# Moving one VectorE scaling per chunk from inside the chunk's first group to the border before it

**Trace summary.** One profiled execution on the slowest core, in us unless ns is written; L12 is line 12 of the kernel. 1 busy time (PEld: TensorE's weight loads), 2 busy tenths in 40 slices (PEclk: granted clock), 3 DMA queues, 4 the chain that ended last, 5 costly groups with the idle time before them and its releaser, 6 DMA issues. The chain is left out here.

```text
span 3876.7 us, 62196 instructions
## 1 busy us (share of the span) xinstructions
PE 2793.7 (72%) x14781; PEld 1869.5 (48%) x14781; DVE 2978.9 (77%) x8260; ACT 1776.5 (46%) x6751; POOL 2447.0 (63%) x2343
## 2 busy tenths in 40 slices
PE   3786777757777754777777547777758587888787
PEld 3564444424544533444454434554434355555555
DVE  8887888857677676677767748888885788888887
ACT  0432233314334343666667424434424366666665
POOL 0774777067777735777776467777741766666632
PEclk9898999956666676666666766666668699999999
DMA  2221111044444433555555144444422777777742
GB/s 70 63 75 51 30 54 41 18 120 139 133 137 138 132 55 99 150 143 148 149 143 134 25 126 137 137 135 140 137 38 102 239 216 213 203 207 209 213 100 77
DMA packets 229356, 472.71 MB, mean 122 GB/s; under 512 B 67882, under 2 KB 119710, under 8 KB 228798
## 3 DMA queue, kind: packets, MB, share of 16 engines
q0 software_dynamic: 116096, 315.14, 31.0%
q1 hardware_dynamic: 112924, 153.66, 12.5%
HBM read 440.49 MB, written 28.11 MB: 121 GB/s over the span
## 5 line engine op out<-in xcount | busy, mean ns | idle before, releaser
L1425 POOL DMA_INDIRECT rows.4<-feats,by_dst_other.1 x464 | 501.0, 1080 | 247.8 <-issue 201.2
L1425 POOL DMA_INDIRECT rows.1<-feats,by_dst_other.1 x464 | 464.3, 1001 | 241.7 <-issue 131.9
L1425 POOL DMA_INDIRECT rows.2<-feats,by_dst_other.1 x464 | 462.5, 997 | 164.6 <-issue 130.4
L392 POOL DMA_INDIRECT by_src_records<-k_rec.1,r_idx.1 x416 | 452.1, 1087 | 174.5 <-issue 123.6
L1425 POOL DMA_INDIRECT rows.3<-feats,by_src_other.1 x440 | 437.2, 994 | 154.8 <-issue 129.3
L1634 ACT ACTIVATE rows.4<-rows.4,xres.1 128x65 f32<-128x65 f32 x1856 | 448.0, 335 | 0.9
L1536 PE MATMUL m_p.3<-rows.3,m_oh.3 128*128 128x260 f32 x880 | 377.8, 578 | 31.2 <-DVE rows.3 L1794 31.1
L1634 ACT ACTIVATE rows.2<-rows.2,e_prob.2 128x33 f32<-128x33 f32 x1856 | 398.0, 315 | 0.0
L1555 PE MATMUL m_p.4<-rows.4,xres.1 128*128 128x264 f32 x1044 | 311.8, 427 | 106.3 <-DVE rows.4 L1794 66.0
L1555 PEld LDWEIGHTS m_p.4<-rows.4,xres.1 128*128 128x128 f32 x1044 | 201.5, 207 | 167.4 <-DVE rows.4 L1794 76.9
L1555 PE MATMUL m_p.2<-rows.2,m_oh.2 128*128 128x272 f32 x522 | 258.1, 595 | 31.2 <-issue 16.5
(11 more groups left out here) (749 smaller groups left out, 6495.8 us busy)
## 6 DMA issues: line engine op xcount, KB each, us to landing
e_line.1<-by_dst_own_row SPq DMA_DIRECT2D x29, 512.0 KB, 4.3
e_line.2<-by_dst_own_row SPq DMA_DIRECT2D x29, 512.0 KB, 4.6
e_line.4<-by_dst_own_row SPq DMA_DIRECT2D x58, 256.0 KB, 5.2
e_line.3<-by_src_own_row SPq DMA_DIRECT2D x27, 512.0 KB, 4.1
r_lows.1<-by_src_low_rows SPq DMA_DIRECT2D x26, 512.0 KB
r_lows.2<-by_dst_low_rows SPq DMA_DIRECT2D x26, 512.0 KB
xres.1<-by_dst_masks SPq DMA_DIRECT2D x232, 48.0 KB
e_mask.2<-by_dst_masks SPq DMA_DIRECT2D x29, 320.0 KB
```

Of the source, the lines that this page charges most:

```text
L392: pool.indirect_dma_start(out=g.records, out_offset=bass.IndirectOffsetOnAxis(ap=g.idx[:, col:col + 1], axis=0), in_=g.k_rec[:, col, :], i ...
L1425: pool.indirect_dma_start(out=rows[:, s % RING, :], out_offset=None, in_=feats, in_offset=bass.IndirectOffsetOnAxis(ap=g.other[:, s:s + 1] ...
```

**Old kernel.**

| what | value |
| --- | --- |
| time, median of 3 | 3879.42 us (3872.1 to 3879.46) |
| the profiled execution: its own time | 3878.63 us |
| its span | 3876.7 us |
| VectorE busy over the span | 2978.9 us (77%) |
| TensorE matmuls busy over the span | 2793.7 us (72%) |
| layer 3's `scale` (L1794) | 116 instances, 3051.0 to 3781.9 us, median 1251 ns |
| 3500 to 3600 us: VectorE busy | 87.03 us |
| 3500 to 3600 us: TensorE matmuls busy | 79.94 us |
| 3500 to 3600 us: ScalarE busy | 62.53 us |
| 3500 to 3600 us: granted TensorE clock | 0.94 |
| 3500 to 3600 us: share of the DMA engines | 0.72 |

**Reference program.**

```python
def _gat_conv(x, src, dst, W, a_src, a_dst, bias, heads, out_ch, n_nodes):
    h = (x @ W).reshape(n_nodes, heads, out_ch)
    alpha_s = jnp.einsum('nhc,hc->nh', h, a_src)
    alpha_d = jnp.einsum('nhc,hc->nh', h, a_dst)
    e = jax.nn.leaky_relu(alpha_s[src] + alpha_d[dst], negative_slope=0.2)
    m = jax.ops.segment_max(e, dst, num_segments=n_nodes)
    ex = jnp.exp(e - m[dst])
    denom = jax.ops.segment_sum(ex, dst, num_segments=n_nodes)
    a = ex / (denom[dst] + 1e-16)
    msg = h[src] * a[:, :, None]
    out = jax.ops.segment_sum(msg, dst, num_segments=n_nodes)
    return out.reshape(n_nodes, heads * out_ch) + bias
...
out1 = _gat_conv(x_norm, src, dst, W1, a_src1, a_dst1, b1, H1, C1, n)
out2 = _gat_conv(x_norm, src, dst, W2, a_src2, a_dst2, b2, H2, C2, n)
x_cat = jax.nn.elu(jnp.concatenate([out1, out2], axis=-1))
unified = x_cat @ Wu + bu
return residual + unified
```

**Patch.** In layer 3 (`NC == 2`), from the second chunk on, `scale` for the second group of a chunk is issued at the end of the chunk before, behind its last two `add_group`s and ahead of the next `score`. Inside the first group it is left out, but for the first chunk. It is moved at 28 borders; the number of instructions stays the same. The other layers keep their order.

```diff
@@ -1850,13 +1850,16 @@
                             rescale(c, tiles[1])
                         if i > 0:
                             add_group(c, 2 * i - 1, tiles[0])
-                        scale(gg + 1)
+                        if i > 0 or c == 0 or NC == 1:
+                            scale(gg + 1)
                         rows_onehot(gg + 2, 0, 2)
                         add_group(c, 2 * i, tiles[1])
                         rows_onehot(gg + 2, 2, 4)
                         if last:
                             add_group(c, 2 * i + 1, tiles[2])
                             add_group(c, 2 * i + 2, tiles[3])
+                            if NC == 2:
+                                scale(gg + 2)
                     else:
                         ids = four_tiles(dve, g, gg, T)
                         if i == 0 and c > 0:
```

**Effect.** The kernel now needs 0.83% more time.

| | before | after |
| --- | --- | --- |
| time, median | 3878.36 us (3872.1 to 3879.46, 4 runs) | 3909.43 us (3903.53 to 3914.17, 4 runs) |
| ratio to before, 95% interval | | 1.0083 (1.0065 to 1.0100) |
| profiled execution: own time, span | 3878.63, 3876.7 us | 3914.17, 3912.3 us |
| 27 chunks of layer 3, from the second `score` (L1706) to the last | 695.7 us (25.77 each) | 727.2 us (26.93 each) |
| 3200 to 3700 us: mean granted clock | 0.94 | 0.88 |

The kernel became 31 us slower. The same 27 chunks took 31.4 us more (727.16 - 695.74), so the whole loss lies in the steady part of layer 3.

The account below looks back on a forecast made before the run. The prediction took VectorE to bound layer 3. Its sum was 28 borders x 0 us, with perhaps 1 us from small gaps and a clock that falls elsewhere: 3878 us, between 3867 and 3888; within 0.2% had chance 0.58.

Parts of the forecast that it names:

- VectorE sets the pace, and the move gains it about 0 at each border.: Layer 3: VectorE is busy 87.03 of 100 us, TensorE 79.94; moving a 1.25 us instruction gains 28 x 0 us.
- The 0.71 us before that add is VectorE's own loading of the tile numbers.: Idle time before the second group's first add, named after TensorE; read as VectorE's own, inputs ready 1.9 us before.
- The strongest way to a gain: At the border, the 0.71 us truly waits for TensorE; half goes, 10 us, 3869 us; faster by over 0.2%: 0.24.
- The second group's first matmul starts about 1 us earlier.: TensorE at the border: that matmul waited 2.32 us for `scale`; afterwards it waits only until the score turn.
- the strongest way to a loss: At each border, gaps of 0.4 us open behind `rescale`: 11 us, 3890 us; slower by over 0.2%: 0.18.
- Nothing later moves: After the border: the score chain starts 1.25 us later, but `largest` stands behind the same VectorE work, so no delay follows.
- perhaps 1 us for a clock that falls elsewhere: Term of the sum, no place given: perhaps 1 us from small gaps and a clock that falls elsewhere.
- the last group, where it placed VectorE's real waits: Chunk's last group: most of VectorE's real waits for matmuls, within 17.3 us, come there and the change leaves it alone.

Follow-up runs that it names:

- the filler: Changed kernel plus useless 128x128 identity matmuls on TensorE ahead of the third group, eight a chunk of layer 3: 3868.76 us, ratio to before 0.9976.
- the kernel before with filler: The kernel before plus the same useless identity matmuls on TensorE ahead of layer 3's third group, scaling not moved: 3877.97 us, ratio to before 0.9992.

**Why the prediction was wrong.**

The forecast was no change, 3878 us, between 3867 and 3888; the kernel took 3909.43 us, 0.83% more (0.65 to 1.00%).

**The main cause.** With the second group's scaling ready early, TensorE finishes a chunk's second group sooner but can't start the third sooner, so the stretch between them, with no more than 1.9 to 2.0 us of small matmuls in it, is 4.2 us long, instead of 3.4 us in the kernel before's chunks without a fall of the clock. The clock then falls from 2.4 to 1.2 GHz just over the third group, in 26 of 27 chunks, where the kernel before has it in 2: its four-instruction matmul sets take 1.97 to 2.10 us instead of 1.05 to 1.13 us. VectorE, which sets the pace, waits there for them, and a chunk takes 26.93 instead of 25.77 us; 27 chunks took 31.4 us more, the whole loss. With one wait added that holds TensorE back to its old timing, and the moved scaling left where the change put it, the kernel took 3875.56 us. With matmuls of no use in the quiet stretch it took 3868.76 us; with as many in other places, 3901.68 us. So it is shown that the idling in the stretch brings the fall and that TensorE's timing brings the loss; that the extra 0.8 us of the stretch is what tips it is argued from the traces alone, as the added wait also brought back TensorE's old idle time at the border.

**"VectorE sets the pace, and the move gains it about 0 at each border."** Right. Last add of a chunk to first add of the second group: 8.58 us before, 8.61 us after.

**"The 0.71 us before that add is VectorE's own loading of the tile numbers."** Right in that it isn't a wait for TensorE: the matmuls now end earlier, and the idle time is still 0.75 us, with "issue" beside it. That it is the loading of tile numbers no run isolates. The profile had named TensorE only because one of its matmuls happened to end 0.1 us before. The strongest way to a gain rested on this wait and is gone.

**"The second group's first matmul starts about 1 us earlier."** Right: 3.86 us after the chunk's last add began (3516.33 - 3512.47), before 4.65 us (3522.12 - 3517.47), so 0.79 us.

**"The scaling covers waits behind `rescale`; gaps of 0.4 us would cost 11 us"**, the strongest way to a loss. It didn't happen: `rescale`, one-hot and first add follow one another with no gap.

**"Nothing later moves", and the term "perhaps 1 us for a clock that falls elsewhere".** This is the step that failed: the term of 1 us measured 31 us. It took an engine with slack to be free to move its idle time. The slack of TensorE is only slack at the fast clock: a set of four matmul instructions that takes 1.05 us there takes 1.97 us at the slow one. And a fall of the clock costs by where it falls. The profile before shows both cases 14 us apart; these are windows of TensorE in it, with the granted clock behind the busy time:

```profile
3498.00:3500.00 2.00, 2.00 (x6) 0.50 0.98 283
...
3510.00:3512.00 2.00, 2.00 (x7) 0.62 0.71 206
3512.00:3514.00 2.00, 2.00 (x7) 0.53 0.67 200
```

And these are VectorE's adds behind the two, from its timeline:

```profile
3500.05 0.71 DVE L1812 TENSOR_TENSOR acc.4<-acc.4,m_p.4 128x528 f32 x1 [0.72 <-PE m_p.4 L1565]
...
3512.57 0.70 DVE L1812 TENSOR_TENSOR acc.4<-acc.4,m_p.4 128x528 f32 x1 [0.91 <-PE m_p.4 L1565]
...
3515.47 0.70 DVE L1812 TENSOR_TENSOR acc.4<-acc.4,m_p.4 128x528 f32 x1 [0.64 <-PE m_p.4 L1565]
```

The same add as the second of these, in the next chunk, where the clock stayed up:

```profile
3537.97 0.70 DVE L1812 TENSOR_TENSOR acc.4<-acc.4,m_p.4 128x528 f32 x1 [0.48 <-issue]
```

The first fall, behind the border, cost nothing: the add waits 0.72 us, as it does at the fast clock. The second, in the last group, cost VectorE 0.43 us (0.91 against 0.48) and 0.64 us more. The chunks of 26.0 us between those of 25.05 us were this cost, there to be read before predicting; they said that a low clock in the wrong place costs about 1 us a chunk. The changed kernel has it over the third group in 26 of 27 chunks, where it costs up to some 2.1 us (in the chunk at 3512 us the fourth add waits 1.90 instead of 0.56 us, the fifth 0.72 us instead of none), and such a chunk takes some 27.2 us. The prediction also held that the last group, where it placed VectorE's real waits, is left alone. It was not: its mean waits before the sixth and seventh add fell from 0.79 to 0.50 us and from 0.19 to 0, as the falls over it stopped.

The page "TensorE: Matmul & The Clock Gate" of the Trainium skill, section "What's actually happening", says it as "the default state is throttled, and activity releases the throttle". The traces agree: the filler raised the mean clock of 3200 to 3700 us from 0.88 to 0.97. The same page of the Trainium skill, section "HAM oscillation — how this bites in real kernels", describes a loop whose matmuls start slow again after each wait, every iteration; the 21 chunks of 26.8 us or more are such a loop, though here the stretch holds some 1.9 us of small matmuls and no idle time in it is longer than 0.86 us in the chunk at 3512 us.

What stays open: the clock fell after each of the 26 stretches of 3.9 us or more in the changed kernel, and after 2 of the 14 of 3.3 to 3.4 us in the kernel before and 2 of the 13 of 3.1 to 3.4 us in the changed kernel with the added wait. Why it does so, and what part the idle time at the border has in it, can't be told from these runs; nor can why the kernel before with filler keeps the low clock of its last group.

**What to carry to other kernels.**

Taking a wait off an engine that doesn't set the pace is not free: its idle time moves, and on TensorE a longer quiet stretch right before matmuls that another engine waits for can halve their speed. Before such a change, look up in the windows view where the granted clock is 0.5, and see whether the pacing engine's waits grow behind it. When it happens, delaying the early matmuls, or filling the quiet stretch directly ahead of the critical ones, gives the time back.

**What the runs showed of the hardware that was not expected.**

- A semaphore wait more on TensorE made the changed kernel 34 us faster (3909.43 to 3875.56 us).
- 2.5 us of useless matmuls a chunk cost nothing and, ahead of the third group, left the changed kernel 0.24% (0.09 to 0.39%) faster than the kernel before; the same number elsewhere in the chunk left it 0.71% (0.54 to 0.88%) slower.
- At 0.5 of the clock a set of four 128x264 matmul instructions took 1.97 us, at 1.0 it took 1.05 us.
